# Target scores spread partly by TensorE, and where a graph attention kernel puts its residual and low parts

## The diff under test

For heads 0 and 1, TensorE multiplies a broadcast column of weights with the own columns of x, which gives the target scores in all partitions at once, and ScalarE and VectorE copy half of each head out of PSUM. Heads 2 and 3 still go over DRAM, from a transposed copy of `d_col`, stored through SyncE's queue. The first masks of pass one are made from chunk 4 of the opening on, where it was 7. The residual is loaded after the last adjacency transfer, and its bias is accumulated behind the low parts of chunk 10. In chunks 9 to 15, ScalarE makes the high part (negated in all of pass two); a transfer of SyncE's queue copies it into the low part's place, and an accumulating transfer of GpSimd's queue adds the f32 product, which leaves the low part. VectorE makes 53 masks in pass two, where it made 40. The semaphores, the new shapes of `d_rows` and `d_spread` and some changed waits are left out here:

```diff
@@ -50,9 +50,10 @@
     NV = 3
-    CAST_FROM = VCHUNKS + 1
+    ADDED_FROM = VCHUNKS + 1
     SPREAD_AT = 12
-    RES_AT = 16
+    RES_CAST = ADDED_FROM + 1
+    TURN_AT = 3
     XLOADS = [512, 512, 1024, 1024, 1024, 1024, 1024, 1024, 512, 512]
@@ -64,8 +65,8 @@
     NEGATED_EARLY = 2
-    EARLY_COMPARES = ((7, 0, 0), (8, 0, 1), (9, 1, 0), (10, 1, 1), (11, 2, 0), (12, 2, 1), (13, 3, 0), (14, 3, 1))
-    EARLY_SIGNS = ((7, 0), (8, 0), (10, 1), (11, 1), (13, 2), (14, 2))
+    EARLY_COMPARES = ((4, 0, 0), (5, 0, 1), (6, 1, 0), (7, 1, 1), (9, 2, 0), (10, 2, 1), (11, 3, 0), (13, 3, 1))
+    EARLY_SIGNS = ((4, 0), (5, 0), (7, 1), (8, 1), (10, 2), (11, 2), (13, 3), (14, 3))
     FIRST_PACK = 12
@@ -75,7 +76,7 @@
     HIGH_AT = 1
-    EARLY_SIGNED = 3
+    EARLY_SIGNED = 4
     FIRST_ENDS = 7
@@ -88,7 +89,7 @@
             return PAIRS[:2] if k % 2 else PAIRS[:1]
-        return PAIRS[:2] if k % 4 == 1 else PAIRS[:1]
+        return PAIRS[:1] if k % 3 == 2 else PAIRS[:2]
     def scalar_pairs(k):
@@ -249,11 +254,17 @@
                 sp.dma_start(x_all[:, starts[i]:starts[i + 1]], xT[:, starts[i]:starts[i + 1]]).then_inc(x_loaded[i], 16)
+            sp.wait_ge(drows_copied, 1)
+            sp.dma_start(d_spread, d_rows[:, :]).then_inc(drows_stored, 16)
             sp.wait_ge(drows_stored, 16)
             sp.wait_ge(a_loaded[SPREAD_AT], 16)
-            sp.dma_start(d_bc[:, HP:HEADS, :], d_spread[HP:HEADS, :].partition_broadcast(P)).then_inc(dbc_loaded[1], 16)
-            sp.wait_ge(a_loaded[RES_AT], 16)
+            sp.dma_start(d_bc[:, HP:HEADS, :], d_spread.rearrange("(h b) p -> h (b p)", h=HEADS)[HP:HEADS, :]
+                         .partition_broadcast(P)).then_inc(dbc_loaded, 16)
+            sp.wait_ge(a_loaded[UNITS - 1], 16)
             sp.dma_start(x_res[:, :, :], x_own.rearrange("(b p) f -> p b f", p=P)).then_inc(res_loaded, 16)
+            for n in range(ADDED_FROM, PASSES * VCHUNKS):
+                sp.wait_ge(hi_ready, n + 1)
+                sp.dma_start(vals[:, n % NV, 1, :, :], vals[:, n % NV, 0, :, :]).then_inc(hi_spread[n], 16)
             out_t = out.rearrange("(b p) f -> p b f", p=P)
@@ -278,14 +289,17 @@
             pe.wait_ge(wa_copied, 1)
+            def spread_target(h, half):
+                nc.tensor.matmul(ps[:, 2 + half, :], w_rhs[:, ROW + h:ROW + h + 1].to_broadcast([P, P]),
+                                 x_all[:, half * PIECE:(half + 1) * PIECE], start=True, stop=True).then_inc(dbc_ready, 1)
+
             loads = 0
...
                     loads += 1
-                if c < PASSES:
-                    nc.tensor.matmul(ps[0:HEADS, 2 + c, :], w_rhs[:, ROW:DCOLS], x_all[:, c * PIECE:(c + 1) * PIECE],
-                                     start=True, stop=True).then_inc(drows_ready, 1)
+                if c < OWN // PIECE:
+                    spread_target(0, c)
                 if c >= HBANKS // 2:
@@ -294,7 +308,18 @@
                 last.then_inc(h_ready, 1)
-
+                if c == OWN // PIECE - 1:
+                    pe.wait_ge(dbc_scalar, 1)
+                    spread_target(1, 0)
+                    pe.wait_ge(dbc_vector, 1)
+                    spread_target(1, 1)
+                if c == TURN_AT:
+                    pe.wait_ge(consts_ready, 1)
+                    pe.wait_ge(dcol_copied, BLKS // CH)
+                    nc.tensor.transpose(ps[0:HEADS * BLKS, 0, 0:P], d_col[:, :, :].rearrange("p h b -> p (h b)"),
+                                        ident[:, :]).then_inc(drows_ready, 1)
+
+            pe.wait_ge(drows_copied, 1)
             pe.wait_ge(mx_ready, 1)
@@ -305,7 +330,9 @@
                 elif b == 2:
-                    pe.wait_ge(drows_copied, PASSES)
+                    pe.wait_ge(dbc_scalar, HP)
+                elif b == 3:
+                    pe.wait_ge(dbc_vector, HP)
                 elif b == HBANK:
@@ -318,7 +345,11 @@
                 elif k == FIRST_UNITS or k % VU == 0:
-                    pe.wait_ge(lo_ready, k // VU + 1)
+                    n = k // VU
+                    if n < ADDED_FROM:
+                        pe.wait_ge(lo_ready, n + 1)
+                    else:
+                        pe.wait_ge(lo_added[n], 16)
                 pe.wait_ge(masks_ready, k + 1)
@@ -367,11 +398,14 @@
                                             ACT.Sign, bias=s_all[:, at:at + 1], saturate=False)
+            def copy_target(h):
+                act.wait_ge(dbc_ready, 2 * h + 1)
+                nc.scalar.copy(d_bc[:, h, 0:PIECE], ps[:, 2, :]).then_inc(dbc_scalar, 1)
+
             turn = 0
             for c in range(CHUNKS):
-                if c < PASSES:
-                    act.wait_ge(drows_ready, c + 1)
-                    nc.scalar.copy(d_rows[:, c * PIECE:(c + 1) * PIECE], ps[0:HEADS, 2 + c, :]).then_inc(drows_copied, 1)
+                if c == 0:
+                    copy_target(0)
                 act.wait_ge(h_ready, c + 1)
@@ -380,11 +414,17 @@
                                tiles[:, :, :, 0:ROW].rearrange("p b t (s w) -> p b t s w", s=PASSES)).then_inc(h_copied, 1)
+                if c == OWN // PIECE - 1:
+                    copy_target(1)
+                if c == TURN_AT:
+                    act.wait_ge(drows_ready, 1)
+                    nc.scalar.copy(d_rows[:, :], ps[0:HEADS * BLKS, 0, 0:P]).then_inc(drows_copied, 1)
                 for at, k in EARLY_SIGNS:
...
                         j, h = scalar_pairs(k)[turn % 2]
-                        act.wait_ge(s_copied, 2)
-                        act.wait_ge(dbc_loaded[0], 16)
+                        act.wait_ge(s_copied, (k * UT + j) // CH + 1)
+                        act.wait_ge(dbc_scalar, h + 1)
+                        act.wait_ge(dbc_vector, h + 1)
                         last = sign(k, j, h)
@@ -399,8 +439,9 @@
                 t0 = CH if n == 0 else 0
-                nc.scalar.copy(vals[:, n % NV, 0, t0:VT, :],
-                               fbuf[:, n % NF, t0 * HP:QV, :, :].rearrange("p (t h) k v -> p t (h k v)", h=HP)).then_inc(hi_ready, 1)
+                nc.scalar.mul(vals[:, n % NV, 0, t0:VT, :],
+                              fbuf[:, n % NF, t0 * HP:QV, :, :].rearrange("p (t h) k v -> p t (h k v)", h=HP),
+                              1.0 if n < VCHUNKS else -1.0).then_inc(hi_ready, 1)
             def signs(k):
@@ -423,11 +464,11 @@
                 if k == UNITS:
-                    act.wait_ge(dbc_loaded[1], 16)
+                    act.wait_ge(dbc_loaded, 16)
                 signs(k)
...
                     high_parts(1)
-                elif k % VU == HIGH_AT and k // VU + 1 < CAST_FROM:
+                elif k % VU == HIGH_AT and k // VU + 1 < PASSES * VCHUNKS:
                     high_parts(k // VU + 1)
@@ -515,6 +556,10 @@
                 return nc.vector.tensor_scalar(neg_s[:, at], s_all[:, at], -1.0, None, ALU.mult)
+            def copy_target(h):
+                dve.wait_ge(dbc_ready, 2 * h + 2)
+                nc.vector.tensor_copy(d_bc[:, h, PIECE:OWN], ps[:, 3, :]).then_inc(dbc_vector, 1)
+
             loads = 0
@@ -523,10 +568,14 @@
                     loads += 1
+                if c == 1:
+                    copy_target(0)
                 dve.wait_ge(h_copied, c + 1)
...
                 nc.vector.tensor_copy(s_tiles[:, :, c * CH:(c + 1) * CH, :], s_in_hp[:, :, c * CH:(c + 1) * CH, :]).then_inc(s_copied, 1)
+                if c == 1:
+                    copy_target(1)
                 if c == S_EARLY - 1:
@@ -591,14 +641,11 @@
             def low_parts(n):
-                if n < CAST_FROM:
-                    dve.wait_ge(hi_ready, n + 1)
-                else:
-                    dve.wait_ge(hi_cast, 16 * (n - CAST_FROM + 1))
+                dve.wait_ge(hi_ready, n + 1)
                 t0 = CH if n == 0 else 0
...
                                         fbuf[:, n % NF, t0 * HP:QV, :, :].rearrange("p (t h) k v -> p t (h k v)", h=HP),
-                                        vals[:, n % NV, 0, t0:VT, :], ALU.subtract).then_inc(lo_ready, 1)
+                                        vals[:, n % NV, 0, t0:VT, :], ALU.subtract if n < VCHUNKS else ALU.add).then_inc(lo_ready, 1)
             def product(n):
@@ -666,8 +713,11 @@
                 if (k + 1) % VU == 0 and n < PASSES * VCHUNKS:
-                    low_parts(n)
+                    if n < ADDED_FROM:
+                        low_parts(n)
                     if n + 1 < PASSES * VCHUNKS:
+                        if n + 1 - NF >= ADDED_FROM:
+                            dve.wait_ge(lo_added[n + 1 - NF], 16)
                         product(n + 1)
@@ -692,7 +742,7 @@
                 sums = ps[:, own, 0:SETS * 2 * PW].rearrange("p b (k c) -> p b k c", k=SETS)
-                step(e, nc.vector.tensor_tensor(raw[:, own, :, 0:PW], sums[:, :, :, 0:PW], raw[:, own, :, PW:2 * PW], ALU.add))
+                step(e, nc.vector.tensor_tensor(raw[:, own, :, 0:PW], raw[:, own, :, PW:2 * PW], sums[:, :, :, 0:PW], ALU.subtract))
             def subtract_masked(e):
```

(38 more changed lines are left out.)

## The computation

```python
h_prime = (x @ weight.T).reshape(n, heads, f_out)          # 8192 x 4 x 32
alpha_src = jnp.sum(h_prime * att_src, axis=-1)
alpha_dst = jnp.sum(h_prime * att_dst, axis=-1)
C = alpha_src[None, :, :] + alpha_dst[:, None, :]
tau = adj_matrix.T[..., None] * jnp.exp(jnp.maximum(0.2 * C, C))
att_weights = tau / jnp.sum(tau, axis=1, keepdims=True)
z = jnp.einsum('mnh,nhf->mhf', adj_t * att_weights, h_prime)
out = layernorm(x + z.reshape(n, heads * f_out) + bias)
```

## The kernel as it stood

| what | before |
|---|---|
| time, median of 3 runs | 260.96 us |
| the profiled execution: its time, its span on the slowest core (core 7) | 258.4 us, 256.7 us |
| spans of the 8 cores | 254.0 to 256.7 us |
| granted TensorE clock, cores 0 and 1; cores 2 to 7 | 0.84; 0.92 to 0.93 |
| PE, DVE, ACT busy on core 7 | 83%, 80%, 80% |
| one mask by ACT, by DVE; one packing; one low part; one high part by ACT | 1.14, 0.75, 1.22, 1.22, 1.01 us |
| first product of pass one; evacuation of its sums | 41.1 us; 138.6 to 141.9 us |
| adjacency stream in GpSimd's queue ends | near 128 us |
| `x_res` loaded: issue, landing | 81.8 us, after 32.4 us |
| bias accumulated: issue, landing | 114.5 us, after 40.1 us |
| cast of chunk 9: issue, landing | 133.6 us, after 23.2 us |
| later casts of a chunk | 2.9 to 3.6 us |
| DMA rate from 135 to 145 us | 19 GB/s at a share of 0.19 |
| packets of instructions for all engines, 100 to 128; 128 to 142; 142 to 156 us | 5; 0; 1 |

### One profiled run, no edit

How to read it: one execution, slowest core, us unless ns; L and a number is a source line. 1 busy time by engine, 2 the same in 40 slices (tenths; PEclk the granted TensorE clock), 3 DMA queues, 4 the chain that set the end, 5 groups by cost and what they waited for, 6 DMA issues and landing times.

```text
span 256.7 us, 7352 instructions; the slowest of 8 cores (254.0 to 256.7 us)
## 1 busy us (share of the span) xinstructions
PE 212.6 (83%) x3289; PEld 208.5 (81%) x3289; DVE 206.0 (80%) x310; ACT 204.1 (80%) x227; POOL 29.3 (11%) x59
## 2 busy tenths in 40 slices
PE   8870858989999999997949006999999999999960
PEld 6670848979999999996949006999999999999960
DVE  2561798999999999979899005999999999990893
ACT  2531865999999999999999993799999999950231
POOL 2129119200000000010000000000100000000121
PEclk9997595999999999999997755899999999999995
DMA  6999999999999999999821231202022022000011
GB/s 122 291 342 135 84 85 87 90 85 89 112 180 84 89 102 98 103 85 89 76 22 20 19 46 21 45 4 42 4 45 45 3 45 43 3 3 3 3 43 41
DMA packets 10880, 18.77 MB, mean 73 GB/s; under 512 B 1116, under 2 KB 4316, under 8 KB 10592
## 3 DMA queue, kind: packets, MB, share of 16 engines
q0 software_dynamic: 6832, 11.87, 46.8%
q1 hardware_dynamic: 3728, 6.23, 9.3%
q10 hardware_dynamic: 288, 0.20, 0.2%
HBM read 41.03 MB, written 0.54 MB: 162 GB/s over the span
## 4 chain that ended last, share of the span: by engine, by line
PE 42%; ACT 23%; DVE 13%; issue 12%; DMA 6%; another core or an unknown queue 1%; POOLq 0%; POOL 0%; DVEq 0%; ACTq 0%
PE ps L333 24%; ACT mask L367 19%; PE ps L329 13%; DVE mask L499 4%; DMA d_bc<-d_spread 3%; DVE mask L510 3%; PE ps L294 3%; DMA d_spread<-d_rows 3%; ACT vals L402 2%; DVE fbuf L607 2%; PE ps L269 1%; DVE vals L599 1%; PE ps L287 1%; ACT hp L381 0%
## 5 line engine op out<-in xcount | busy, mean ns | idle before, releaser
L333 PE MATMUL ps<-vals,mask 128*128 128x132 f16 x2048 | 185.7, 223 | 14.7 <-issue 14.7
L367 ACT ACTIVATE mask<-d_bc,s_all 128x1024 fp8e4<-128x1024 f32 x166 | 174.6, 1136 | 14.1 <-DMA d_bc<-d_spread 8.3
L333 PEld LDWEIGHTS ps<-vals,mask 128*128 128x128 fp8e4 x2048 | 162.3, 98 | 14.9 <-issue 14.9
L329 PE MATMUL ps<-vals,x_all 128*128 128x132 f16 x512 | 91.0, 223 | 5.1 <-DVE mask L510 5.1
L329 PE MATMUL ps<-vals,adj_low 128*128 128x132 f16 x512 | 92.9, 225 | 1.1 <-DVE mask L510 1.1
L499 DVE TENSOR_SCALAR mask<-d_bc,neg_s 128x1024 fp8e4<-128x1024 f32 x90 | 65.3, 745 | 7.4 <-DMA d_bc<-d_spread 7.4
L329 PEld LDWEIGHTS ps<-vals,x_all 128*128 128x128 fp8e4 x512 | 49.8, 97 | 5.5 <-DVE mask L510 5.5
L329 PEld LDWEIGHTS ps<-vals,adj_low 128*128 128x128 fp8e4 x512 | 50.7, 99 | 1.3 <-DVE mask L510 1.3
L510 DVE SCALAR_TENSOR_TENSOR mask<-mask,x_all 128x1024 int32<-128x1024 int32 x32 | 38.8, 1216 | 4.3 <-DMA x_all<-in_adj 3.4
L510 DVE SCALAR_TENSOR_TENSOR mask<-mask,adj_low 128x1024 int32<-128x1024 int32 x32 | 38.9, 1216 | 0.1
L599 DVE TENSOR_TENSOR vals<-fbuf,vals 128x1056 f16<-128x1056 f32 (+1 forms) x16 | 19.4, 1215 | 16.0 <-DMA vals<-fbuf 16.0
(11 more groups left out here) (87 smaller groups left out, 72.3 us busy)
## 6 DMA issues: line engine op xcount, KB each, us to landing
adj_low<-in_adj POOLq DMA_DIRECT2D x16, 256.0 KB, 29.3
x_all<-in_adj POOLq DMA_DIRECT2D x16, 256.0 KB, 65.8
x_all<-in_xT SPq DMA_DIRECT2D x6, 512.0 KB, 10.1
vals<-fbuf POOLq DMA_DIRECT2D x7, 264.0 KB, 3.6
x_all<-in_xT SPq DMA_DIRECT2D x4, 256.0 KB, 8.6
d_bc<-d_spread POOLq DMA_DIRECT2D x1, 1024.0 KB, 8.9
d_bc<-d_spread SPq DMA_DIRECT2D x1, 1024.0 KB, 11.7
x_res<-in_x_own SPq DMA_DIRECT2D x1, 512.0 KB, 32.4
```

Of the source, the lines that this page charges most:

```text
L329: nc.tensor.matmul(ps[:, b, HP * 2 * PW:SETS * 2 * PW].rearrange("p (l h v) -> p l h v", l=2, h=HP), adj_unit(u)[:, j, m], v.rearrange("p ...
L333: last = nc.tensor.matmul(ps[:, b, h * 2 * PW:(h + 1) * 2 * PW].rearrange("p (l w) -> p l w", l=2), mask8[:, k % NMASK, h, j, m], v[:, :, ...
L367: return nc.scalar.activation(mask8[:, k % NMASK, h, j, :], d_bc[:, i * HP + h, :], ACT.Sign, bias=s_all[:, at:at + 1], saturate=False)
```

## A guess before measuring

The slowest core, core 1 at a granted clock of 0.81, was taken to set the time: 5 us (opening) + 1 (adjacency) + 4 (a few microseconds more) = 10 us off 261 us, thus 251 us, between 242 and 261 us.

## Measured

Change in run time: +1.5%.

The changed kernel took 266.19 us, median of 21 runs, against 260.48 us for the kernel before, median of 21 runs. The kernel is slower by 1.5%: the ratio is 1.0152, with a 95% interval of 1.0116 to 1.0188. It is taken from the fast executions alone, those in which no half of the chip fell behind the other at a lower clock (five of the 21 of the changed kernel, with a median of 264.71 us), and the two medians over all executions lie 2.2% apart. The profiled execution took 261.52 us; its slowest core, core 3, spanned 259.8 us, and the cores lay between 245.0 and 259.8 us.

A forecast was written before the change was run, and what follows sets the result against it.

The forecast's parts named there:

- a good part of the stall comes back: Pass two, behind chunk 10: the bias transfer, moved but not removed, stalls full-clock cores again for 5 to 10 us.
- Cores with a full clock gain 5 to 10 us in pass two: Pass two: part of the 14.7 us TensorE stall goes and 13 masks move from ScalarE to VectorE; gain 5 to 10 us.
- The cores at a granted clock of 0.81 have nearly no stall to lose and gain 10 us: Slowest core, core 1, 3.0 us of stall: opening 5, adjacency 1 and 4 us more, from 261 to 251 us.
- The opening takes 5 us off: Before pass one's first product at 41.1 us: matmuls and copies replace the scores' DRAM store and load, saving 5 us.
- the adjacency stream starts earlier: Adjacency loads, ending near 128 us: an earlier start and no residual among them give about 1 us more.
- The rival: Pass two: seven 264 KB accumulations at 13 us against 11, plus a 15 us bias stall: about 270 us; slower 0.12.

## Review

### Why the prediction was wrong

The prediction was 251 us, within 242 to 261 us, with 0.70 for faster by over 2%, 0.18 for within 2% and 0.12 for slower. The kernel took 266.19 us and was slower by 1.5%.

The main cause of the measured outcome is the transfer that adds the bias to the residual. It was left in the kernel, and the change made its stall cost 17 us where it had cost 6. On one chip, taking the transfer out of the kernel before brought it from 257.65 to 251.63 us, 6.0 us; taking it out of the changed kernel brought it to 248.44 us, from the 265.34 us that it took with the transfer in its place and only VectorE's addition of the residual moved. Without the transfer in either, the change is a gain of 3.2 us; the 11 us by which the transfer costs more turn it into a loss. The difference isn't one of clocks: at a full clock alone, the transfer raised the median core span from 247.5 to 253.6 us in the kernel before and from 235.9 to 252.8 us in the changed one, 6 against 17 us.

The granted clock is the second term, and the slowest core carries it. On that chip no core span of the kernel before, with or without the transfer, had a mean clock under 0.88 (0 of 88), and 74 of 112 of the kernels with the change had, the slowest core of each of their 14 runs among them. With the transfer in both, the median spans at a full clock were alike, 253.6 us before and 252.8 us with the change (VectorE's addition moved); at the low clock the latter's was 260.7 us. So, by core spans, a gain of 11.5 us at a full clock is used up by 11 us more for the transfer, and some 8 us for the clock come on top.

Point by point:

- *"The change doesn't remove that transfer", a good part of the stall comes back, 5 to 10 us.* The mechanism was right, the size was not. (The stalls of before didn't end when the bias landed at 154.6 us on core 7, as was read, but 2 us later.) The stall was 11.7 to 16.9 us on four cores of the profile and 1.2 to 5.2 us on the other four. On the first four the transfer took 28 to 30 us, on the others 18 to 20 us. While it ran on the slowest core, no packet of instructions landed from 155 to 175 us, and TensorE stood 16.6 us with nothing to wait for. Without the transfer no such idle time was left.
- *Cores with a full clock gain 5 to 10 us in pass two.* Without the transfer they did: 235.9 us against 247.5 us for the kernel before without it, opening included. With it that was gone, because the sum priced the stall of before at its length. It was 10.9 to 15.0 us long on six cores but worth only 6.0 us. ScalarE worked on, 9.74 of 10 us, while TensorE stood, and so built a lead in masks; with the transfer taken out of the kernel before, TensorE ran out of masks near the end of pass two instead, waited 2.5 and 2.6 us, and its clock fell to 0.66 of full from 220 to 230 us. The change took 6.6 us of work from ScalarE. Without the transfer, the changed kernel has no wait of TensorE from 140 us on, so a stall there has nothing to replace. In the new stall ScalarE and VectorE were busy 0.00 of 10 us, and its whole length moved the end. That the lighter ScalarE is what took the payback away is argued from these rows; no run gave ScalarE its masks back. It wasn't VectorE's wait for the bias that did it: with the addition of the residual moved ten units on, TensorE stood 15.0 us all the same, and the time was 265.34 us.
- *The cores at a granted clock of 0.81 have nearly no stall to lose and gain 10 us (5 for the opening, 1 for the adjacency, 4 in pass two).* This is the step that failed, for the predicted time came from it: the sum had no stall in it for these cores. They had been read off core 1, whose stall was 3.0 us. That goes with the bias having landed there at 146.5 us, not at 153 to 156 us as on six others, and not with its clock. With the bias moved back to its old place, two cores with a low clock had stalls of 16.6 and 17.4 us, and with the residual's addition moved, all eight cores of the profile had a low clock and stalls of 10.2 to 15.0 us. In the 21 runs their median span was 261.0 us, up to 266 us, against 246.0 us once the transfer was out.
- *The opening takes 5 us off, and the adjacency stream starts earlier.* The first product started 3.1 us earlier on core 3. (ScalarE's own work from 8 to 41 us, put at some 21 us like VectorE's, was 16.6 us before.) The stream started later, not earlier: two of its units slipped in before the last of x, which then landed at 25.7 instead of 18.9 us. Pass one ended later on that core, by the evacuation that starts at 139.6 instead of 136.5 us. That these two units delayed x is read from the traces; no run tried it alone. In spite of it, with the bias out and on one chip, the kernel with the new opening took 246.83 us (with head 1's scores in PSUM banks of their own) and the one with the old opening 253.7 us. That gain lies in the low-clock cores, 244.5 against 251.5 us; at a full clock they were alike, 238.0 us (two spans) against 238.2 us.
- *The rival, accumulating transfers at 20 GB/s that take 13 us each, and a stall of 15 us behind the bias.* The stall came, the slow accumulations didn't: they landed after 4.2 us in the median, and the copies ahead of them after 2.5 us. Only the copy caught beside the bias took 23.2 us on core 3.
- Moving the bias back to the end of the adjacency stream didn't help: 263.74 us. Which of the two places it has mattered little. On one core the stall then fell into the end of pass one, and ScalarE, busy 0.30 of 10 us from 140 to 150 us, stood there as well.

What stays open: why the transfer takes 18 us on some cores and 30 us on others, and whether it is its 512-byte rows or the accumulation that makes it slow. No run changed these. The runs show that the transfer causes the stall; that TensorE lacks instructions meanwhile is read from the missing packets. And whether the change brings the low clock isn't settled: the counts on one chip say so (0 of 88 against 74 of 112), but on another the kernel before had it on 34 of 56 core spans.

### What to carry to other kernels

A stall's length isn't its price: look what the other engines did in it. If an engine that is short of time worked on, as ScalarE did here (11 to 15 us of stall, 6 us of cost), the stall is in part paid back; where that engine has less to do, a stall like it can cost its full length, as here 17 us. So take the stall away before, or together with, the work of the engine that hides it.

When TensorE stands on "issue", look in the same stretch at which packets of instructions landed and which transfer filled the engines. A small transfer (here 1,024 rows of 512 bytes at 20 GB/s) can cost far more than its size suggests.

Read a quantity that sets the predicted time off all eight cores. One core's short stall was taken here for a property of its clock. And compare cores of equal clock before you put a difference down to a cause.

### What the runs showed of the hardware

One accumulating transfer of 512 KB, a row of 512 bytes added 1,024 times, ran at some 20 GB/s for 18 to 30 us, and hardly a packet of instructions reached the core meanwhile: none from 155 to 175 us on core 3, one on core 7. The seven accumulating transfers of 264 KB took 4.2 us in the median (3.9 to 6.5 us on core 3). The Trainium skill (DMA: Bandwidth & Descriptors, "Queues, rings and completion order") says that a DMA engine takes turns between its queues and changes over only at the end of a packet. By that rule an instruction packet should wait for one packet of the bias at most. The profile counts 497 packets of 512 bytes on 16 engines in 13 us, so one on each engine every 0.4 us (an estimate from these counts), and no instruction packet for 20 us; the trace fits the rule only if a packet in its sense is nearly the whole share of an engine, which no run here shows.

The granted clock has a value between its levels of 1.2 and 2.4 GHz: 0.81 of the full clock, which some cores kept for over 150 us of dense work, and then lost again under the same work (core 0 of the kernel with head 1's scores in banks of their own: 0.81 at 160 us, 1.00 from 176 us). It came always for two neighbouring cores at once (0 and 1, 2 and 3, 4 and 5, 6 and 7), cost them 6 to 13 us, and was on 0 of 56 core spans of the kernel before on one chip and on 34 of 56 on another. The Trainium skill (TensorE: Matmul & The Clock Gate, "Seeing it yourself") tells of a peak-current limit of 13/16 that takes a whole die and holds while the load lasts. The value agrees; the reach and the end don't: in the profile of the changed kernel without the transfer, cores 2 and 3 ran at 0.85 and 0.86 while 0 and 1 of their die ran at 0.95 and 0.96, and there the measurement decides. What makes a pair fall isn't known: neither the new opening nor TensorE's gap in it was needed, though 30 of 32 core spans had it with the new opening and 18 of 40 with the old one, on one chip and with the rest of the change in both.
